# Nine expert tiles of the first eight batches computed during the other scatters, and half of the residual sums on VectorE

**Profile.** How to read it: one execution, slowest core, us unless ns; L and a number is a source line. 1 busy time by engine, 2 the same in 40 slices (tenths; PEclk the granted TensorE clock), 3 DMA queues, 4 the chain that set the end, 5 groups by cost and what they waited for, 6 DMA issues and landing times.

```text
span 194.2 us, 4760 instructions
## 1 busy us (share of the span) xinstructions
PE 163.2 (84%) x1185; PEld 137.4 (71%) x1185; DVE 133.5 (69%) x631; ACT 116.1 (60%) x345; POOL 130.6 (67%) x184
## 2 busy tenths in 40 slices
PE   5669888999999999953069779999999999999910
PEld 2358756786787787842023579999999999999910
DVE  4788799999999999997550666667666675754200
ACT  4788887887888888532040336655656665575400
POOL 5563976479877777787870524888778677788540
PEclk9999999999999999999757999999999999999995
DMA  3999430000000110110111222333222120101100
GB/s 99 275 438 430 170 110 2 0 29 31 27 27 29 31 43 27 31 41 27 55 43 41 58 57 68 101 89 94 82 58 75 54 69 27 44 19 50 33 2 0
DMA packets 10137, 14.50 MB, mean 75 GB/s; under 512 B 2217, under 2 KB 8235, under 8 KB 9726
## 3 DMA queue, kind: packets, MB, share of 16 engines
q1 hardware_dynamic: 7328, 9.16, 14.5%
q0 software_dynamic: 2416, 4.77, 7.4%
q10 hardware_dynamic: 366, 0.27, 0.6%
HBM read 9.42 MB, written 5.22 MB: 75 GB/s over the span
## 4 chain that ended last, share of the span: by engine, by line
PE 39%; POOL 20%; issue 17%; DVE 8%; DMA 5%; ACT 4%; SPq 3%; POOLq 1%; ACTq 0%; DVEq 0%
PE bank L656 18%; POOL expert_rows L398 10%; PE banks_kv L646 9%; PE bank L646 8%; POOL resid L444 4%; POOL rstd L421 3%; DVE stat L878 2%; DMA x_sb<-x 2%; POOL rstd L454 2%; DMA got<-expert_rows 2%; SPq L303 1%; DMA expert_rows<-rows,pos 1%; DVE rows L984 1%; PE banks_kv L640 1%; SPq L306 1%
## 5 line engine op out<-in xcount | busy, mean ns | idle before, releaser
L472 POOL DMA_INDIRECT out<-done,got x39 | 39.8, 1021 | 12.5 <-issue 9.7
L656 PE MATMUL bank<-w_sb,hid 128*128 x312 | 41.5, 276 | 0.0
L656 PEld LDWEIGHTS bank<-w_sb,hid 128*128 128x128 f32 x312 | 37.9, 192 | 0.3
L398 POOL DMA_INDIRECT expert_rows<-rows,pos x32 | 32.1, 1004 | 8.4 <-issue 8.1
L1135 DVE SCALAR_TENSOR_TENSOR done<-bank,gate,got 128x128 f32<-128x128 f32 x39 | 13.6, 348 | 13.4 <-PE bank L656 13.4
L646 PE MATMUL banks_kv<-got_T,w_tile 128*128 128x128 f32 x160 | 21.1, 275 | 0.0
L769 ACT COPY w_tile<-w_sb 128x512 f32 x19 | 11.7, 618 | 14.3 <-DVE tile_row L1092 8.3
L646 PE MATMUL bank<-got_T,w_tile 128*128 128x128 f32 x152 | 20.1, 275 | 0.0
L646 PEld LDWEIGHTS banks_kv<-got_T,w_tile 128*128 128x128 f32 x160 | 19.4, 192 | 0.0
L782 ACT ACTIVATE hid<-banks_kv 128x512 f32<-128x512 f32 x20 | 11.9, 597 | 11.9 <-PE banks_kv L646 11.9
L613 PE MATMUL banks_proj<-wpj,attnT 128*128 128x265 f32 x64 | 18.7, 386 | 0.0
(11 more groups left out here) (170 smaller groups left out, 392.1 us busy)
## 6 DMA issues: line engine op xcount, KB each, us to landing
w_sb<-w SPq DMA_DIRECT2D x2, 2048.0 KB, 15.5
got<-expert_rows SPq DMA_DIRECT2D x39, 65.0 KB, 1.8
x_sb<-x SPq DMA_DIRECT2D x1, 1024.0 KB, 8.5
out<-done,got POOLq DMA_INDIRECT x39
expert_rows<-pad_rows POOLq DMA_DIRECT2D x1, 520.0 KB, 5.3
x_sb<-x SPq DMA_DIRECT2D x1, 512.0 KB, 6.5
expert_rows<-rows,pos POOLq DMA_INDIRECT x32, 2.4
x_sb<-x SPq DMA_DIRECT2D x2, 128.0 KB, 3.4
```

What stands on the lines that cost most here:

```text
L398: g.indirect_dma_start(out=rows_dram, in_=rows[:, b, t, :], out_offset=bass.IndirectOffsetOnAxis(ap=pos[:, b, t:t + 1], axis=0), in_offset ...
L472: g.indirect_dma_start(out=out, out_offset=bass.IndirectOffsetOnAxis(ap=got[:, t9, TOKEN:TOKEN + 1].bitcast(I32), axis=0), in_=done[:, t9, ...
L656: mm = t_.matmul(y_ps[h], hid[:, h, c, :], w2_sb[:, bass.ds(expert * HID + P * c, P)], start=c == 0, stop=c == CH - 1)
```

**Starting point.**

| | us |
|---|---|
| median of 3 runs | 195.9 (195.87 to 196.83) |
| time of the profiled execution | 195.88 |
| its span | 194.2 |
| TensorE busy | 163.2 (84%) |
| VectorE busy | 133.5 (69%) |
| GpSimd busy | 130.6 (67%) |
| ScalarE busy | 116.1 (60%) |

**Computes.**

```python
def attn(H):                      # 16 heads of 8, linear attention
    qkv = H @ W_qkv.T + b_qkv
    q, k = elu(q) + 1, elu(k) + 1
    out = (q @ (k.T @ v)) / clip(q . sum(k), 1e-6)       # per batch and head
    out = layernorm(out @ W_proj.T + b_proj) * gamma + beta
    return out + H
def ffn(x):                       # 8 experts, 128 -> 512 -> 128
    w = softmax(top 2 of x @ Wr)  # only the first expert's result is used
    return w[0] * (gelu(x @ W1[top1]) @ W2[top1])
x = x + attn(layernorm(x))
x = x + ffn(layernorm(x))
```

**Modification.** Of the first 2048 tokens at least nine tiles of 128 rows are full, whichever experts they go to, since eight experts can leave at most 8 x 127 rows over. Once the rows of batches 0 to 7 are counted, a table of nine full tiles is made in pass 1. SyncE loads these tiles' rows and a W1 slice for each straight from DRAM; they are normalised on ScalarE, and multiplied on TensorE in the place of the filler. The main table then has 30 tiles and leaves these rows out. The last two groups' ranks move behind the step loop of TensorE. For batches 8 to 15 VectorE computes `resid`. Buffers, semaphores and the arithmetic of the early table are left out of the diff.

```diff
-    NT = TOK // P + E - 1
...
+    EARLY_B = 8
+    EARLY = -(-(EARLY_B * SEQ - E * (P - 1)) // P)
+    NT = NT_ALL - EARLY
+    EARLY_SETS = [(0, 3), (3, 6), (6, EARLY)]
...
-        y_ps = [bank[4 + h][:, 0:D] for h in range(2)]
+        y_ps = [bank[5 + h][:, 0:D] for h in range(2)]
...
+        def resid_ready(b):
+
+            return (S["resid_done"], b + 1) if b < RESID_OF_POOL else (S["late_resid_done"], b + 1 - RESID_OF_POOL)
...
+        def gathered(t):
+
+            return 16 * (t // UT + 1 + (t % UT < EARLY))
...
+        EARLY_STORES_FIRST = 3
+
+        FINISH_EARLY = {0: 6, 2: 7, 3: 8}
+        POWER_AFTER = (NB - 4, 0)
...
@@ SyncE
+            sp.wait_ge(S["early_table_done"], 1)
+            sp.wait_ge(S["early_scattered"], 16 * EARLY_B * TB)
+            for t in range(EARLY):
+                row = sp.value_load(early_row[t:t + 1, 0:1], min_val=0, max_val=E * REGION - P)
+                sp.dma_start(early_got[:, t, :], rows_dram[bass.ds(row, P), :]).then_inc(got_in[t], 16)
+            for t in range(EARLY):
+                expert = sp.value_load(early_expert[t:t + 1, 0:1], min_val=0, max_val=E - 1)
+                sp.dma_start(early_w1[:, t, :], w1[:, bass.ds(expert * HID, HID)]).then_inc(early_w1_in[early_set(t)], 16)
...
-            sp.wait_ge(S["padding_in"], 16)
-            sp.wait_ge(S["scattered"], 16 * NB * TB)
+            sp.wait_ge(S["early_moments_done"], len(EARLY_SETS))
+            sp.wait_ge(S["scattered"], 16 * (NB - EARLY_B) * TB)
...
@@ GpSimd
+            def early_power(n):
+                lo, hi = EARLY_SETS[n]
+                pool.wait_ge(S["early_eps_added"], n + 1)
+                g.tensor_tensor(early_rstd[:, lo:hi], early_var[:, lo:hi], neg_half[:, 0:hi - lo], ALU.pow)\
+                 .then_inc(S["early_rstd_done"], 1)
+
+            def early_store(t):
+                pool.wait_ge(S["early_out_ready"], t + 1)
+                pool.sem_inc(S["passed_gate"], 1)
+                g.indirect_dma_start(
+                    out=out, out_offset=bass.IndirectOffsetOnAxis(
+                        ap=early_got[:, t, TOKEN:TOKEN + 1].bitcast(I32), axis=0),
+                    in_=early_out[:, t, :], in_offset=None, bounds_check=TOK - 1, oob_is_err=False)\
+                 .then_inc(S["early_stored"], 16)
...
-                        if b >= NB - 2:
-                            pool.sem_inc(S["last_rows_leave"], 1)
+                        if b == NB - 2:
+                            early_power(1)
+                        if b == NB - 1:
+                            early_power(2)
                         for t in range(TB):
                             scatter(b, t)
+                            if (b, t) == POWER_AFTER:
+                                early_power(0)
...
-                if b4 is not None:
+                if b4 is not None and b4 < RESID_OF_POOL:
...
+            pass_1(0, LAST_STEP, step)
+            for t in range(EARLY_STORES_FIRST):
+                early_store(t)
...
+                if EARLY_STORES_FIRST <= s < EARLY:
+                    early_store(s)
+                if t9 == 0:
+
+                    pool.wait_ge(S["early_stored"], 16 * EARLY)
...
@@ TensorE
+                if s == place_step(EARLY_B) + 1:
+
+                    pe.wait_ge(S["kvsum_done"], s - 3)
+                    pe.wait_ge(S["seen_done"], EARLY_GROUP + 1)
+                    t_.matmul(count_ps, ones_h[:, :], seen[:, :], start=True, stop=True)\
+                      .then_inc(S["early_count_in_ps"], 1)
...
+            def turn_early(t):
+                pe.wait_ge(S["early_n_done"], t + 1)
+                t_.transpose(got_ps[t % 2], early_n[:, t % 3, :], ident[:, :]).then_inc(S["early_turned"], 1)
+
+            def early_hidden(t):
+                h = t % 2
+                pe.wait_ge(S["early_T_done"], t + 1)
+                lo, hi = EARLY_SETS[early_set(t)]
+                pe.wait_ge(early_w1_in[early_set(t)], 16 * (hi - lo))
+                for c in range(CH):
+                    mm = t_.matmul(hid_ps[h][:, c, :], early_w1[:, t, P * c:P * c + P], early_T[:, h, :],
+                                   start=True, stop=True)
+                mm.then_inc(S["early_hid_in_ps"], 1)
+
+            def early_result(t):
+                h = t % 2
+                expert = pe.value_load(early_expert[t:t + 1, 0:1], min_val=0, max_val=E - 1)
+                pe.wait_ge(S["early_hid_done"], t + 1)
+                if t >= 2:
+                    pe.wait_ge(S["early_out_ready"], t - 1)
+                for c in range(CH):
+                    mm = t_.matmul(y_ps[h], early_hid[:, h, c, :], w2_sb[:, bass.ds(expert * HID + P * c, P)],
+                                   start=c == 0, stop=c == CH - 1)
+                mm.then_inc(S["early_y_in_ps"], 1)
+
+            def count_rows():
+                pe.wait_ge(S["seen_done"], len(GROUPS))
+                pe.wait_ge(S["pos_sel_done"], len(GROUPS))
+                t_.matmul(count_ps, ones_h[:, :], seen[:, :], start=True, stop=True).then_inc(S["counts_in_ps"], 1)
+
+            pass_1(0, NB + 4, step)
+
+            pe.wait_ge(S["early_table_done"], 1)
             pe.wait_ge(S["ffn_in"], 32)
-            pe.wait_ge(S["table_done"], 1)
-
-            keep_busy(BUSY_BETWEEN, bank[3][:, :])
-            for b in (1, 2):
-                pe.wait_ge(S["last_rows_leave"], b)
-                keep_busy(BUSY_BETWEEN, bank[3][:, :])
-            pe.wait_ge(S["scattered"], 16 * NB * TB)
-            keep_busy(BUSY_BEFORE_TILES, bank[3][:, :])
+            pe.wait_ge(S["phik_done"], NB)
+            pe.wait_ge(S["phiq_done"], NB)
+            pe.wait_ge(S["logit_b_done"], NB)
+            ranks(len(GROUPS) - 2, NB + 4)
+            turn_early(0)
+            turn_early(1)
+            early_hidden(0)
+            turn_early(2)
+            early_hidden(1)
+            ranks(len(GROUPS) - 1, NB + 5)
+            pe.wait_ge(S["attn_done"], NB)
+            early_result(0)
+            turn_early(3)
+            early_hidden(2)
+            pe.wait_ge(S["x1_done"], NB)
+            pe.wait_ge(S["logit_a_done"], NB)
+            early_result(1)
+            count_rows()
+            for t in range(4, EARLY + 2):
+                if t < EARLY:
+                    turn_early(t)
+                if t - 1 < EARLY:
+                    early_hidden(t - 1)
+                early_result(t - 2)
...
@@ ScalarE
+            def normalise_early(t):
+                n = early_set(t)
+                act.wait_ge(S["early_nb_done"], n + 1)
+                if t >= 3:
+                    act.wait_ge(S["early_turned"], t - 2)
+                a.activation(early_n[:, t % 3, :], early_got[:, t, 0:D], ACT.Identity,
+                             bias=early_nb[:, t:t + 1], scale=early_rstd[:, t:t + 1]).then_inc(S["early_n_done"], 1)
+
+            def early_rows(t):
+                act.wait_ge(S["early_turned"], t + 1)
+                a.copy(early_T[:, t % 2, :], got_ps[t % 2]).then_inc(S["early_T_done"], 1)
+
+            def early_gelu(t):
+                act.wait_ge(S["early_hid_in_ps"], t + 1)
+                a.activation(early_hid[:, t % 2, :, :], hid_ps[t % 2], ACT.Gelu).then_inc(S["early_hid_done"], 1)
+
+            def early_tanh_of(n):
+                lo, hi = EARLY_SETS[n]
+                act.wait_ge(S["early_gap_done"], n + 1)
+                a.activation(early_tanh[:, lo:hi], early_gap[:, lo:hi], ACT.Tanh, scale=0.5)\
+                 .then_inc(S["early_tanh_done"], 1)
+
+            pass_1(0, NB + 4, step)
             act.wait_ge(S["pool_const"], 2)
             a.activation(table_taker[:, :], ident[:, 0:1], ACT.Gelu)
+            pass_1(NB + 5, LAST_STEP, step)
+            normalise_early(0)
+            normalise_early(1)
+            early_rows(0)
+            normalise_early(2)
+            early_tanh_of(0)
+            for t in range(1, EARLY + 1):
+                if t < EARLY:
+                    early_rows(t)
+                early_gelu(t - 1)
+                if t + 2 < EARLY:
+                    normalise_early(t + 2)
+                if t + 2 in (EARLY_SETS[1][0], EARLY_SETS[2][0]):
+                    early_tanh_of(1 if t + 2 == EARLY_SETS[1][0] else 2)
+                if t == EARLY - 3:
+                    act.wait_ge(S["ffn_in"], 32)
+                    act.wait_ge(S["table_done"], 1)
+                    load_w1(1)
+                    load_w1(3)
...
@@ VectorE
+            def read_early_count():
+                v.memset(early_reached[:, 0:1], 1.0)
+                dve.wait_ge(S["early_count_in_ps"], 1)
+                v.scalar_tensor_tensor(early_f[:, :], count_ps, 1.0 / P, tiles_const[:, :], ALU.mult, ALU.subtract)\
+                 .then_inc(S["early_count_read"], 1)
...
+            def early_tiles_of_experts():
+
+                dve.wait_ge(S["early_count_read"], 1)
...
+            def early_bounds():
+                dve.wait_ge(S["early_step"], steps[0])
...
+            def early_table():
```

(193 more changed lines are left out.)

20 lines of the change are left out of this document (7 added, 13 removed).

**Forecast.** TensorE's expert tiles were taken to bound the kernel to its end: early tiles and restart to 116.5 us, 57 for 30 tiles, 8.2 of stores, 1.7 above the span, 0.6 for VectorE: 184.0 us, range 179.5 to 189.0.

**After the run.** The kernel now needs 3.0% less time.

The changed kernel took 190.39 us (median of 4 runs, 188.62 to 191.39) against 196.12 us before; ratio 0.9699, 95% interval 0.9668 to 0.9731. That is 5.7 us faster, against 12 forecast, and the time lies above the range of 179.5 to 189.0. The profiled execution took 190.0 us, with a span of 188.1.

The account below looks back on a forecast made before the run.

Parts of the forecast that it names:

- first group of an early tile: TensorE after the last projections: first hidden matmul of the nine moved tiles, estimated to start at 95 us.
- nine tiles at 1.90: TensorE: nine tiles, 17.1 us, leave the stage that sets the end and end at 112 us at full clock.
- slow clock and waits among them: TensorE's nine early tiles: 3 us added for a slow clock and for waits on VectorE.
- restart and delays of the 30 tiles: TensorE after the early tiles: 1.5 us to restart the pipeline for the 30 tiles left, giving 116.5 us.
- 30 tiles at 1.90: TensorE's main stage: the 30 tiles left need 57 us, ending at 173.5 us.
- from the last matmul to the end of the span: End of the kernel: 8.2 us of stores with TensorE idle, giving 181.7 us.
- time above the span: Whole kernel: the profiled time was 1.7 us above its span, giving 183.4 us.
- early table and sums on VectorE: VectorE in the batches: takes the sum over, besides the early table; 0.6 us put on the forecast sum.
- The strongest case that the forecast named for the other side: TensorE: nine tiles at half clock, 3.8 us each, ending at 129 us; time 197.5 us; slower given 0.03.
- The tail: End of the kernel: 8.2 us of stores after TensorE's tiles, counted from 186 us.
- The batches: Batches before the expert tiles: expected to end within 2 us of where they did, rather later.
- Its premise, that GpSimd paces the batches: Batches: GpSimd sets their pace and gets rid of 0.75 us in each of eight.

**Why the forecast had the direction and missed the size.**

The main cause of the gain is that nine of 39 expert tiles, 17.1 us of TensorE's time at 1.90 us a tile, leave the stage that sets the end and begin while the last rows are scattered. It does not need the other half of the change: with the residual sums of batches 8 to 15 put back on GpSimd the kernel still took 189.4 us, against 190.4 with them on VectorE and 196.1 before. Two rows of TensorE before, its first expert turn and its last two groups, give the account:

```profile
107.96 0.33 PE L640 MATMUL bank<-ident,got_n 128*128 128x128 f32 x1 [0.60 <-DVE got_n L1114]
...
183.03 2.09 PE L656 MATMUL bank<-w_sb,hid 128*128 x16
```

The first turn of a tile of the main table came at 107.96 us before and at 118.35 after, 10.4 us later. With 0.89 us for a group the last one ended at 184.8 us before and 179.1 after. Less 1.90 us a tile, the stage lost 2.8 us to delays before and 3.7 after; behind it the span had 9.4 us left before and 9.0 after. So 17.1 - 10.4 - 1.0 + 0.4 = 6.1 us, the difference of the two spans, 194.2 and 188.1.

The main cause that 5.7 us came out and not 12 is two delays on TensorE's path that the forecast had priced at little or nothing, 2.2 us each: the queue in which the early tiles' W1 slices are issued, and GpSimd's early stores between the powers of the main tiles. The forecast was a sum; its terms beside what the profiled execution (190.0 us) shows:

| term | forecast, us | measured, us |
|---|---|---|
| first group of an early tile | 95.0 | 97.19 |
| nine tiles at 1.90 | 17.1 | 17.1 |
| slow clock and waits among them | 3.0 | 118.35 - 97.19 - 17.1 = 4.06 |
| restart and delays of the 30 tiles | 1.5 | 178.19 + 0.89 - 118.35 - 57.0 = 3.73 |
| 30 tiles at 1.90 | 57.0 | 57.0 |
| from the last matmul to the end of the span | 8.2 | 188.1 - 179.08 = 9.02 |
| time above the span | 1.7 | 1.9 |
| early table and sums on VectorE | 0.6 | no row of its own |

- **The start, mis-sized by 2.2 us.** The first step that failed is the 95 us for the first group. The forecast knew that the early tiles need W1 slices of their own, but priced no queue. SyncE issues all nine row loads and then the nine slices, one every 1.1 us, and can't begin before the early table, at 80 us. The first set's slices landed at 97 us, 2.29 us after TensorE was ready. With the first three slices issued ahead of the later rows the first group came at 94.85 us, as forecast, the first main turn 2.8 us earlier, and the kernel took 186.25 us. The Trainium skill (DMA: Bandwidth & Descriptors, section "Issuing engines are not separate DMA queues") says that issuing from several engines saves only the time to initiate a DMA, usually small beside the DMA itself. Here that time was not small: 18 issues of 1.1 us in a row, each slice landing 3.6 us after its issue. Whether a second issuing engine would help no run shows; the DMA engines were busy for 0.80 of the time from 92 to 104 us.
- **The slow clock, about right.** The 3 us allowed for it and for waits became 4.06: three groups of eight at half clock cost about 2.7 us, 0.89 us more for each, and a wait of 0.88 us for a normalised tile came on top; 0.5 us have no name. With filler in TensorE's idle time the three groups ran at full clock and the kernel took 186.74 us. The strongest case that the forecast named for the other side, all nine tiles at half clock, did not come: the clock was back after three groups.
- **The main stage, mis-sized by 2.2 us.** The second step that failed is the 1.5 us to restart the pipeline. It looked at TensorE alone, and lay below the 2.8 us that the same count gives for the kernel before. GpSimd stores the early tiles in the same in-order queue in which it takes the powers of the main tiles, six stores of 1.3 us among them, and then waits for their landing; TensorE had waits of 0.90 and 1.29 us there. With six stores issued ahead of the first main tile, in time in which GpSimd was idle, these waits became 0.26 us and none, the stretch of the 30 tiles went from 59.84 to 57.28 us (58.46 to 59.58 in the other kernels with the old order), and the kernel took 187.27 us.
- **The tail.** It was counted from 186 us, the edge of a row in which TensorE is idle, and not from the end of the last group, 0.8 us short.
- **The batches.** The forecast that they would end within 2 us, rather later, holds: the last projection began at 90.76 us, against 89.53 before. Its premise, that GpSimd paces the batches, is not borne out: from the projection of batch 7 to that of batch 13 there are 27.13 us, and 27.20 with the sums back on GpSimd. Only the last two batches are later there, by 1.0 us, and this does not reach the end, because the first tile waits for W1 either way. The sum takes 0.41 us on VectorE, near the 0.36 of the forecast.

With the first W1 slices issued early, filler in TensorE's idle time and six stores ahead of the main tiles, all in one kernel, it took 184.78 us, close to the forecast 184; its first main turn came at 115.66 us and its stretch of 30 tiles was 57.35 us long. That the waits explain the miss is shown in that sense; their prices don't add, since an early W1 slice and filler remove much the same time. The longest wait of TensorE that is left in that kernel is one of 1.09 us, in which an early tile's normalisation stands behind the main table in VectorE's order; taking it away was not tried.

Part of the spread between runs, 188.62 to 191.39 us for the changed kernel, may come from the landing that GpSimd waits for: from the last early store's issue to the first main store there were 4.62 us in the changed kernel's profile, 4.49 in that with the sums on GpSimd, 4.08 in that with filler and 3.15 with W1 ahead, under the same order of stores. This was seen in one profile each; no run took the wait for the landing away.

**What to carry to other kernels.**

Work moved into a hole is worth its length only if its inputs are there when the hole opens: trace each input (here rows and weights) to the queue that brings it, and count that queue's issues. Then look at what the moved work leaves behind in the in-order queues of the next stage, here the stores between the powers. When several waits sit before the same instruction, price them together, since removing one may give all that the others would.

**What was unexpected.**

Three one-place edits, none of which takes real work away, were worth 3 to 4 us each alone and 5.6 together, by medians of runs that spread over 0.5 to 2.8 us. And the clock did not fall at one place, though the first pass is the same: in the changed kernel it fell within the microsecond in which TensorE went idle (0.72 from 92 to 93 us), in the kernel with filler it was already at 0.52 from 91 to 92, and in that with six stores first at 0.63 from 89 to 90, so that in these two some or all of the last projections ran at half clock. In the first two TensorE had waited twice for about 1.5 us before, in the third once. What decides the moment is not shown.
